# Attention in a three-stage kernel: softmax sums for all 128 partitions, every key tile, and a norm in two operations

**Profiler page.** One profiled execution on the slowest core, in us unless ns is written; L12 is line 12 of the kernel. 1 busy time (PEld: TensorE's weight loads), 2 busy tenths in 40 slices (PEclk: granted clock), 3 DMA queues, 4 the chain that ended last, 5 costly groups with the idle time before them and its releaser, 6 DMA issues.

```text
span 1370.4 us, 23498 instructions; the slowest of 8 cores (1356.8 to 1370.4 us)
## 1 busy us (share of the span) xinstructions
PE 1212.6 (88%) x7938; PEld 567.2 (41%) x7938; DVE 755.8 (55%) x1453; ACT 900.0 (66%) x1169; POOL 114.1 (8%) x125
## 2 busy tenths in 40 slices
PE   4878889998998998888999999999999889899984
PEld 2445556544343442222233333333323345566652
DVE  3564878854352111555556666666666733667773
ACT  2555456554432236999999999999999233545544
POOL 3100001102010000000200010000001100010011
PEclk9989999999999999999999999999999999999997
DMA  9994366947370005000111141114112662366543
GB/s 194 221 158 83 65 136 129 195 93 138 58 159 16 1 0 155 1 1 1 47 40 39 39 70 39 40 39 70 39 40 70 113 143 38 75 145 147 113 123 108
DMA packets 178275, 115.88 MB, mean 85 GB/s; under 512 B 144096, under 2 KB 158176, under 8 KB 177648
## 3 DMA queue, kind: packets, MB, share of 16 engines
q1 hardware_dynamic: 152016, 58.23, 22.1%
q0 software_dynamic: 26144, 56.15, 17.7%
HBM read 68.79 MB, written 25.17 MB: 69 GB/s over the span
## 4 chain that ended last, share of the span: by engine, by line
PE 48%; ACT 24%; issue 10%; DVE 7%; DMA 5%; DVEq 4%; SPq 1%; ACTq 0%; POOL 0%; POOLq 0%
ACT PT L1373 19%; PE PS L588 8%; PE PS L628 8%; PE PS L1124 8%; PE PS L1321 4%; PE PS L1137 4%; PE PS L1282 4%; PE PS L1340 4%; DMA f2hT<-f2hb 3%; PE PS L639 2%; PE PS L1348 2%; PE PS L1149 1%; DVE st L805 1%; DVEq L806 1%; PE PS L1092 1%
## 5 line engine op out<-in xcount | busy, mean ns | idle before, releaser
L1373 ACT ACTIVATE PT<-PS,biasP 128x1024 bf16<-128x1024 f32 x512 | 520.2, 1160 | 16.0 <-PE PS L1321 16.0
L1321 PE MATMUL PS<-Q,K 64*128 64x512 bf16 x1024 | 201.0, 383 | 43.2 <-ACT PT L1373 39.9
L1340 PE MATMUL PS<-PT,vals 128*64 128x512 bf16 x1024 | 208.5, 404 | 0.6 <-ACT PT L1373 0.6
L1321 PEld LDWEIGHTS PS<-Q,K 64*128 64x128 bf16 x1024 | 57.6, 92 | 176.1 <-issue 175.8
L1384 DVE RECIPROCAL rec<-rec 64x512 f32<-64x512 f32 x32 | 107.0, 3345 | 3.3 <-issue 0.4
L628 PE MATMUL PS<-f1hT,wcn 128*128 128x256 bf16 x768 | 96.2, 288 | 10.6 <-DMA f1hT<-f1hb 8.8
L1340 PEld LDWEIGHTS PS<-PT,vals 128*64 128x64 bf16 x1024 | 56.1, 106 | 117.1 <-issue 117.1
L1348 PE MATMUL PS<-PT,ones_c 128*32 128x512 bf16 x1024 | 102.4, 390 | 0.0
L628 PE MATMUL PS<-f2hT,wcn 128*128 128x256 bf16 x768 | 89.4, 276 | 10.7 <-DMA f2hT<-f2hb 10.5
L588 PE MATMUL PS<-f1wcn,XT 128*128 128x512 bf16 x384 | 94.4, 388 | 0.0
L588 PE MATMUL PS<-f2wcn,XT 128*128 128x512 bf16 x384 | 91.8, 380 | 0.2 <-ACT f2uv L747 0.2
(11 more groups left out here) (223 smaller groups left out, 1538.7 us busy)
## 6 DMA issues: line engine op xcount, KB each, us to landing
f1xl<-xs POOLq DMA_DIRECT2D x22, 512.0 KB, 6.7
x1d<-f1xl POOLq DMA_DIRECT2D x16, 512.0 KB, 7.0
xr<-x1d SPq DMA_DIRECT2D x16, 512.0 KB, 4.2
x2d<-xr SPq DMA_DIRECT2D x16, 512.0 KB, 3.5
f2xl<-x2d POOLq DMA_DIRECT2D x16, 512.0 KB, 5.2
y<-f2xl POOLq DMA_DIRECT2D x16, 512.0 KB, 3.3
wpf<-Wpj SPq DMA_DIRECT2D x4, 1024.0 KB, 11.1
f1wcn<-cw POOLq DMA_DIRECT2D x2, 1024.0 KB, 17.3
```

The costliest lines, as they stand in the source:

```text
L1321: mm = pe.matmul(PS[0:128, s0 + 512 * h:s0 + 512 * h + QBL], KB[kt // 4][64 * h:64 * h + 64, ko:ko + 128], QB[qb][64 * h:64 * h + 64, p * ...
L1340: pe.matmul(PS[64 * h:64 * h + 64, o:o + QBL], vals[:, v:v + 64], PT[(g - 2) % 4][:, h * QBL:(h + 1) * QBL], start=(kt == 0), stop=(kt == ...
L1373: act.activation(PT[g % 4][:], PS[0:128, s0:s0 + 1024], AF.Exp, bias=biasP[:, p:p + 1], scale=0.125).then_inc(sem("t_exp"), 1)
```

**Old kernel.**

| | before |
|---|---|
| time, median of 3 runs | 1379.44 us (1372.59, 1379.44, 1439.87) |
| profiled execution | 1371.94 us, span of its slowest core 1370.4 us |
| exponentials, L1373 | x512, 529.1 to 1063.1 us, busy 520.2 us |
| scores, values, sums on TensorE | 201.0, 208.5, 102.4 us busy |
| the norm on VectorE: copy, addition, reciprocal, one multiplication of 32x512 | 0.69, 0.68, 3.34, 0.69 us |
| granted TensorE clock | 1.00 from 560 to 1120 us |

**Task.**

```python
x = x + 0.5 * ffn(layernorm(x))        # coupling net 1024-1024-512-256-1, three cycles
x = x + attn(layernorm(x))             # x: 8 x 2048 x 1024
x = x + 0.5 * ffn(layernorm(x))

def attn(x):                           # 16 heads of 64, LoRA of rank 8 in qkv and proj
    q, k, v = split_heads(lora_linear(x, W_qkv, b_qkv, A_qkv, B_qkv))
    attn = softmax(einsum('bhnd,bhmd->bhnm', q, k) * 64 ** -0.5)
    out = einsum('bhnm,bhmd->bhnd', attn, v)
    return lora_linear(out, W_proj, b_proj, A_proj, B_proj)
```

**Change tried.** The sums are now taken at every key tile by two matmuls of 64 columns, one per head, at the same tile positions as the values. Each head's sum stands on all 64 partitions of its values. The norm is one reciprocal of 128x512 straight from PSUM and one multiplication of 128x512. `t_sum` is signalled after the reciprocal; the wait for `p_ev` stands at `kt` 0, ahead of the values, and no longer at `kt` 1.

```diff
@@ pe_attn
+                if pp >= 9:
+                    pe.wait_ge(sem("p_ev"), pp - 8)
             o = pv_bank(pp)
             for h in range(2):
                 v = kt * D + (2 * p + h) * 64
                 pe.matmul(PS[64 * h:64 * h + 64, o:o + QBL], vals[:, v:v + 64],
                           PT[(g - 2) % 4][:, h * QBL:(h + 1) * QBL], start=(kt == 0), stop=(kt == KT - 1),
                           tile_position=(0, 64 * h))
-            if kt == 1 and pp >= 9:
-                pe.wait_ge(sem("p_ev"), pp - 8)
-            if kt % 2 == 1:
-                for i in range(4):
-                    h = i % 2
-                    mm = pe.matmul(PS[32 * i:32 * i + 32, o + 512:o + 512 + QBL], ones_c[:, 0:32],
-                                   PT[(g - 3 + i // 2) % 4][:, h * QBL:(h + 1) * QBL],
-                                   start=(kt == 1), stop=(kt == KT - 1), tile_position=(0, 32 * i))
+            for h in range(2):
+                mm = pe.matmul(PS[64 * h:64 * h + 64, o + 512:o + 512 + QBL], ones_c[:],
+                               PT[(g - 2) % 4][:, h * QBL:(h + 1) * QBL], start=(kt == 0), stop=(kt == KT - 1),
+                               tile_position=(0, 64 * h))
@@ dve_norm
         dve.wait_ge(sem("t_pv"), pp + 1)
-        dve.tensor_copy(r[0:64], PS[64:128, o + 512:o + 512 + QBL])
+        dve.reciprocal(r[:], PS[0:128, o + 512:o + 512 + QBL]).then_inc(sem("t_sum"), 1)
         dve.drain()
-        dve.tensor_tensor(r[0:64], r[0:64], PS[0:64, o + 512:o + 512 + QBL], ALU.add).then_inc(sem("t_sum"), 1)
-        dve.drain()
-        dve.reciprocal(r[0:64], r[0:64])
-        dve.drain()
-        for i in range(4):
-            h = i // 2
-            last = dve.tensor_tensor(QB[qb][32 * i:32 * i + 32, p * QBL:(p + 1) * QBL], PS[32 * i:32 * i + 32, o:o + QBL],
-                                     r[32 * h:32 * h + 32], ALU.mult)
-        last.then_inc(sem("t_norm"), 1)
+        dve.tensor_tensor(QB[qb][:, p * QBL:(p + 1) * QBL], PS[0:128, o:o + QBL], r[:], ALU.mult
+                          ).then_inc(sem("t_norm"), 1)
```

**Estimate beforehand.** Attention was taken as bound by ScalarE's exponentials. Projection groups +11.5, merges and column sums +2.5 and the last norm -3 sum to +11 us on a base near 1376: 1387 us, range 1375 to 1416.

**Effect.** New time over old: 1.0066, so slower.

The changed kernel took 1383.52 us (median of 16 runs), the kernel before 1374.35 us in the same comparison. The ratio is 1.0066, 95% interval 1.0046 to 1.0085: slower by about 9 us, which is inside 2%. The prediction was 1387 us, range 1375 to 1416.

What follows compares the result with a forecast made beforehand.

Steps and rivals of the forecast that it cites:

- The price of a set of sums: At each key tile: the new sum pair, following the values at the same tile positions, takes 0.24 us, not 0.33.
- Units without projection keep their time: Attention units without projection: TensorE's step of 0.90 us stays under the exponentials' 0.984 us, so no time is added.
- The projection groups: Behind each group of four projection matmuls in attention: ScalarE idles 0.24 us longer, 48 times, +11.5 us.
- Merges and column sums at tile 10: Even tile 10 of attention units: this work also adds delay, about 18 times 0.15 us, +2.5 us.
- The last norm: End of attention, where TensorE waits 2.69 us: copy, addition and three multiplications go, 3.4 us, counted as -3.
- The way to a loss of over 2%: Attention steps: sum pairs cost 0.33 us, TensorE cannot catch up after groups; +45, about 1421 us; chance 0.19.

**Why the prediction was right, and what it mis-sized.**

The forecast was a small loss, 1387 us where the kernel before takes about 1376; measured was a loss of 0.66% (0.46 to 0.85), about 9 us, 1383.5 us. Direction, main cause and size held. Half of a small term was not there, and two readings of the rows were off without entering the sum.

The main cause: attention goes over 512 steps, each with scores on TensorE, one exponential on ScalarE and the values on TensorE; the sums used to stand at odd key tiles only, and the groups of four projection matmuls at even ones. With sums at every tile, a pair of sum matmuls stands between values and projection, so the next scores come 0.22 us later (from scores to scores 1.85 us in place of 1.63), and ScalarE, which bounds attention, idles that much longer behind each of the 48 groups: 0.47 us in place of 0.26. Its idle time in attention rose from 16.0 to 25.9 us, and attention from 533.9 to 544.9 us; the 1.1 us beyond the idle time stand at the eight merges (small matmuls at tile 10 of the units without projection), which are delayed in the same way. Leaving the sums out at just the tiles with other work behind them, projection groups, merges or column sums, brought attention to 531.7 us and the kernel to 0.995 of the time before; leaving as many out at tiles 1, 3 and 5 left attention at 545.0 us and the kernel at 1.0048. The place of the work counts, not its amount.

Point by point:

- The price of a set of sums. The prediction read from the rows that a change of the array tile's shape makes a set cost 0.33 us and that matmuls of one shape cost 0.24 us, and took 0.24 for sums that share the values' tile positions. The trace shows 0.24 us from values to sums. With the same sums in four matmuls of 32 columns it was 0.34 us, attention took 560.2 us and the kernel 1.0164 of the time before. The Trainium skill states in "TensorEngine Tiling (Array Packing)", Key Properties, that switching the tiling mode, though not a mere switch of tile, drains TensorE. By that rule sums in the mode of the values (the same shape of array tile) save one drain in a step; the two runs agree, 0.24 against 0.34 us. That matmuls of one shape follow at 0.24 us was thus right, and a step of TensorE, put at 0.90 us, measured 0.87 (scores at 925.36 and 926.23 us, behind a projection group).
- Units without projection keep their time, apart from their merges: held. In the changed kernel 135 exponentials there ran in 136.87 us without a listed pause, 1.1 us longer than as many before, and that is the merges' share. The premise was off: the prediction put an exponential's step at 0.984 us from "61 in 60 us", but a window's count includes those cut by its edges. Twelve in a row take 12.16 us; less about 1.13 us for one, over 11 distances, that is about 1.00 us. TensorE's 0.87 us stays under it, and neither figure entered the sum.
- The projection groups, two in each of 24 units, +11.5 us: the mechanism held and the size was a little high, 48 times 0.21 or nearly 10 us, since the pair adds 0.22 us and not 0.24 between scores.
- Merges and column sums at tile 10, 18 times 0.15 or +2.5 us: half of this term failed. The eight merges cost 0.14 us each, 1.1 us in all, as forecast: a unit with a merge went from 16.08 to 16.22 us, though no pause of ScalarE is listed there. The eleven column sums added nothing: behind them the idle time went from 0.42 to 0.60 us, by no more than elsewhere (0.26 to 0.47), and their units grew by 0.41 us against 0.42 for those without.
- The last norm, -3 us: held. The wait of TensorE that disappeared was 2.5 us, and from the last exponential to the work behind the norm it went from 11.5 to 8.7 us. With the copy, the addition and the four-part multiplication put back, attention stayed at 545.0 us, TensorE again waited 2.7 us for the last norm, and the distance was 11.6 us. The whole time, 1.0078 of before, is too coarse to show it.
- The parts together: +11.0 in attention and -2.8 at its end are about +8 us by the traces, where the prediction had +14 and -3, so +11. The difference is the column sums and the group's 0.21 us in place of 0.24, and both are small against the whole.
- The way to a loss of over 2%: it set the added work, 256 sets of 0.33 us or 85 us, against TensorE's recorded waits for exponentials, 40 us, and got +45 us. The run with 32 columns has just these sets and cost 26 us in attention (560.2 less 533.9). So TensorE had about 59 us to spare (85 less 26), not 40. An estimate from the distances between starts in the kernel before agrees: 512 scores and values at 0.66 us, 256 sets of sums at 0.33 and 48 projection groups at 0.97 need about 469 us, and with a few us for merges and column sums some 60 of the 534 us of attention are left. The recorded end of a matmul lies behind the point at which the next can start (0.39 us against a distance of 0.32), so waits read from ends come out short.

**What to carry to other kernels.**

Where one engine bounds a stage and another feeds it with a fixed lead, look for the step with the most work between two deliveries, not at the average load: here TensorE took on 33 us of busy time in attention (491 to 525) at a cost of 11, and all of that came back by leaving the new work out in three of 16 steps. Put work that can be spread where the inserted work is not. When small matmuls have to be added, give them the tile shape of their neighbour: here that was worth 15 us of attention. And look for a loss in the distances between starts too, as the pauses listed missed the 1.1 us at the merges.

**What the runs showed of the hardware.**

- Two matmuls of 64 columns behind two of the same tile positions start 0.24 us later, with their weight loads recorded 0.03 us after the first pair's start; four matmuls of 32 columns in the same place start 0.34 us later, and their weights load only then.
- A VectorE reciprocal of 128x512 straight from PSUM takes 3.35 us, and one of 64x512 from SBUF took 3.34 us. The multiplication took 0.69 us for 128x512 and for each of the four of 32x512, so four times the partitions cost it nothing.
- TensorE work taken out of steps in which it had time to spare went into its own waits: with the sums left out at tiles 1, 3 and 5, 96 pairs of 512, its waits for exponentials rose from 1.1 to 26.7 us, and attention took 545.0 us against 544.9 with all sums.
- The recorded pauses of an engine can miss a delay: at a merge an exponential started 1.26 us behind the one ahead of it, in place of 1.11 before the change, and no pause is listed.
